# Attention and routed experts on one core: values stored by key, weights loaded matrix by matrix, and key transfers shared between two queues

### What is the reference?

```python
q = (x @ Wq + bq).reshape(B, S, H, hd).transpose(0, 2, 1, 3)     # k and v alike
scores = jnp.einsum('bhqd,bhkd->bhqk', q, k) * scale
allowed = (j <= i) & (i - j < WINDOW)
attn = jax.nn.softmax(jnp.where(allowed, scores, NEG_INF), axis=-1)
out = jnp.einsum('bhqk,bhkd->bhqd', attn, v)
x = _layernorm(x + out.transpose(0, 2, 1, 3).reshape(B, S, D) @ Wo + bo)
logits = xf @ gate_w
top_w, top_idx = jax.lax.top_k(logits, 2)
h = jax.nn.gelu(jnp.einsum('td,edf->tef', xf, w1) + b1, approximate=False)
y = jnp.einsum('tef,efd->ted', h, w2) + b2
x = _layernorm(x + jnp.einsum('ted,te->td', y, combine))
```

### What does the change do?

- The values are stored in DRAM by key: for each block of 32 keys, and each half of the heads, with all blocks of one key side by side. The store of a half quad is 4 transfers, and the gather of a half quad is still 2, now with one run of 8 blocks for each partition.
- In SyncE's list the two stores stand together, then the gather of the first half; the gather of the second half comes in the next quad, behind the keys. x is loaded after another wait.
- Three of a quad's six key transfers are issued from ScalarE's queue.
- Weights are loaded a matrix at a time, one or two a quad in quads 0 to 13, and split in steps that follow them; before, they came as two matrices of two experts at once in quads 1 to 4.
- Some masks, the bias parts and the output biases of the experts are made by another engine or in another step.

```diff
-SPLIT_FROM, SPLIT_EVERY = 3 * QT, 2
+PIECE_QUAD = [0, 1, 2, 3, 4, 5, 5, 6, 7, 8, 9, 9, 10, 11, 12, 13]
+SPLIT_STEP = [QT * q + 10 + 2 * (q in PIECE_QUAD[:k]) for k, q in enumerate(PIECE_QUAD)]
...
-        vwin = nc.dram_tensor("vwin", (2, WINDOW + QS, 2 * VC), FP32, kind="Internal").ap()
+        vwin = nc.dram_tensor("vwin", (2, 2, WINDOW, 1 + QT * NJ, VC), FP32, kind="Internal").ap()
...
             def load_x(g):
                 if 0 <= g < QUADS:
-                    reach(sp, proj_full, QT * (g - 2))
+                    reach(sp, v_full, 2 * (g - 2))
...
                     for part, have in enumerate((0, 0, 1)):
-                        for l in range(GL):
+                        for l in range(1):
...
             def spread_v(g, h):
...
-                    sp.dma_start(vwin[p, r:r + QS // 2, :].rearrange("(n t) c -> t n c", n=QT // 2),
-                                 v_nat[:, p, h * QT // 2:(h + 1) * QT // 2, :]).then_inc(vwin_out[p][h], 16)
+                    for n in range(h * QT // 2, (h + 1) * QT // 2):
+                        for b in range(2):
+                            sp.dma_start(vwin[p, b, :, 1 + n * NJ:1 + (n + 1) * NJ, :].rearrange("k j c -> j k c"),
+                                         v_nat[:, p, n, b * VC:(b + 1) * VC]).then_inc(vwin_out[p][h], 16)
 
             def gather_v(g, h):
...
-                        sp.dma_start(VB[64 * b:64 * b + 64, p, b, m:m + QT * NJ // 2, :],
-                                     view(vwin[p, r:r + 2 * WINDOW, b * VC:(b + 1) * VC], [[WINDOW * 2 * VC, QT * NJ // 2], [1, VC]])).then_inc(vb_in[p][h], 16)
+                        first = vwin[p, b, :, h * many:(h + 1) * many, :]
+                        keys = bass.AP(tensor=first.tensor, offset=first.offset, ap=[[VC, 2], [(1 + QT * NJ) * VC, WINDOW], [1, many * VC]])
+                        sp.dma_start(VB[64 * b:64 * b + 64, p, b, h * many:(h + 1) * many, :], keys).then_inc(vb_in[p][h], 16)
...
             for g in range(QUADS):
                 spread_k(g + 1)
+                if g:
+                    gather_v(g, 1)
                 load_x(g + 2)
                 spread_q(g + 1)
-                for h in range(2):
-                    spread_v(g + 1, h)
-                    gather_v(g + 1, h)
-                if g == 5:
+                spread_v(g + 1, 0)
+                spread_v(g + 1, 1)
+                gather_v(g + 1, 0)
+                for k, quad in enumerate(PIECE_QUAD):
+                    if quad == g:
+                        e, n = k // 2, k % 2
+                        sp.dma_start(wall_words[:, e, n * F:(n + 1) * F], (w1, w2)[n][:, e, :]).then_inc(w_in[k], 16)
+                if g == 2:
...
-                if 1 <= g <= NE // 2:
-                    e = 2 * (g - 1)
-                    for n, w in enumerate((w1, w2)):
-                        sp.dma_start(wall_words[:, e:e + 2, n * F:(n + 1) * F], w[:, e:e + 2, :]).then_inc(w_in[g - 1], 16)
...
+            def spread_k_upper(g):
+                if 0 <= g < QUADS:
+                    act.wait_ge(k_split, g + 1)
+                    act.wait_ge(km_zero[g % 2], 1)
+                    reach(act, scores_full, 2 * QT * (g - 1))
+                    for part, have in enumerate((0, 0, 1)):
+                        r = MR + part * GL * HD + HD
+                        act.dma_start(KM[r:r + HD, g % 2, 1, :, WINDOW:], k_nat[GH * HD:, g % 2, have, :]).then_inc(km_in[g % 2], 16)
...
                 exps(s, 0)
                 split_of(s)
                 if s == FIRST:
-                    hot_even()
+                    spread_k_upper(0)
                 exps(s, 1)
+                if s >= 0 and s % QT == 1:
+                    spread_k_upper(s // QT + 1)
                 split_high(s)
```

More of the change, by code:

```diff
@@ L253, in build @@
         masks_odd = sem("masks_odd")
+        masks_odd_pool = sem("masks_odd_pool")
         xT_in = [sem(f"xT_in_{n}") for n in range(3)]
@@ L305, in build @@
         pos_done = sem("pos_done")
-        w_in = [sem(f"w_in_{n}") for n in range(NE // 2)]
+        w_in = [sem(f"w_in_{n}") for n in range(2 * NE)]
         b1_in = sem("b1_in")
@@ L433, in spread_v @@
                 if 0 <= g < QUADS:
-                    p, r = g % 2, WINDOW + h * QS // 2
+                    p = g % 2
                     reach(sp, v_done, 2 * g + h + 1)
@@ L437, in spread_v @@
                         reach(sp, vb_in[p][n], 32 * (g // 2))
-                    sp.dma_start(vwin[p, r:r + QS // 2, :].rearrange("(n t) c -> t n c", n=QT // 2),
-                                 v_nat[:, p, h * QT // 2:(h + 1) * QT // 2, :]).then_inc(vwin_out[p][h], 16)
+                    for n in range(h * QT // 2, (h + 1) * QT // 2):
+                        for b in range(2):
+                            sp.dma_start(vwin[p, b, :, 1 + n * NJ:1 + (n + 1) * NJ, :].rearrange("k j c -> j k c"),
+                                         v_nat[:, p, n, b * VC:(b + 1) * VC]).then_inc(vwin_out[p][h], 16)
             def gather_v(g, h):
                 if 0 <= g < QUADS:
-                    p, m, r = g % 2, h * QT * NJ // 2, h * QS // 2
-                    reach(sp, vwin_out[p][h], 16 * (g // 2 + 1))
+                    p, many = g % 2, QT * NJ // 2
+                    reach(sp, vwin_out[p][h], 64 * (g // 2 + 1))
                     reach(sp, pv_full, 2 * QT * (g - 1))
                     for b in range(2):
-                        sp.dma_start(VB[64 * b:64 * b + 64, p, b, m:m + QT * NJ // 2, :],
-                                     view(vwin[p, r:r + 2 * WINDOW, b * VC:(b + 1) * VC], [[WINDOW * 2 * VC, QT * NJ // 2], [1, VC]])).then_inc(vb_in[p][h], 16)
+                        first = vwin[p, b, :, h * many:(h + 1) * many, :]
+                        keys = bass.AP(tensor=first.tensor, offset=first.offset, ap=[[VC, 2], [(1 + QT * NJ) * VC, WINDOW], [1, many * VC]])
+                        sp.dma_start(VB[64 * b:64 * b + 64, p, b, h * many:(h + 1) * many, :], keys).then_inc(vb_in[p][h], 16)
             sp.wait_ge(zeroed, ZEROED)
             for p in range(2):
-                sp.dma_start(vwin[p, 0:WINDOW, :], padrow[0:WINDOW, :, :].rearrange("t n c -> t (n c)")[:, 0:2 * VC]).then_inc(vpad_out, 16)
+                sp.dma_start(vwin[p, :, :, 0, :].rearrange("b k c -> k b c"), padrow[0:WINDOW, :, 0:VC]).then_inc(vpad_out, 16)
             spread_k(0)
@@ L457, in _ @@
             sp.wait_ge(vb_zero, 1)
-            for h in range(2):
-                spread_v(0, h)
-                gather_v(0, h)
+            spread_v(0, 0)
+            spread_v(0, 1)
+            gather_v(0, 0)
+            gather_v(0, 1)
             for g in range(QUADS):
                 spread_k(g + 1)
+                if g:
+                    gather_v(g, 1)
                 load_x(g + 2)
                 spread_q(g + 1)
-                for h in range(2):
-                    spread_v(g + 1, h)
-                    gather_v(g + 1, h)
-                if g == 5:
+                spread_v(g + 1, 0)
[6 more added lines that the diff above has]
+                if g == 2:
                     sp.dma_start(b1_all, b1).then_inc(b1_in, 16)
@@ L472, in _ @@
                         sp.dma_start(b2raw[row:row + 1, :, :], b2.rearrange("(a e) d -> a e d", a=1)).then_inc(b2_in, 16)
+                if g == 3:
                     sp.dma_start(xs[NE * REGION:NE * REGION + NT, :].rearrange("(n p) c -> p n c", p=P), padrow[:, :, :]).then_inc(tail_out, 16)
-                if 1 <= g <= NE // 2:
-                    e = 2 * (g - 1)
-                    for n, w in enumerate((w1, w2)):
-                        sp.dma_start(wall_words[:, e:e + 2, n * F:(n + 1) * F], w[:, e:e + 2, :]).then_inc(w_in[g - 1], 16)
             sp.wait_ge(pad_done, 1)
@@ L485, in _ @@
             sp.wait_ge(w_lo, 2 * NE)
-            sp.wait_ge(b2_done, 2)
+            sp.wait_ge(b2_done, 3)
             def load_rows(s):
@@ L551, in _ @@
             pool.wait_ge(km_zero[1], 1)
[L552 to L555, removed]
             pool.wait_ge(qhot_in, 16)
             for gh in range(GH):
-                nc.gpsimd.tensor_copy(*hot_groups(1, gh, gh + 1)).then_inc(masks_odd, 1)
-                pool.wait_ge(masks_odd, H + gh + 1)
+                nc.gpsimd.tensor_copy(*hot_groups(1, gh, gh + 1)).then_inc(masks_odd_pool, 1)
+                pool.wait_ge(masks_odd_pool, gh + 1)
+            pool.wait_ge(kmask_in, 16)
+            for h in range(H // 2, H):
+                nc.gpsimd.tensor_copy(*mask_heads(1, h, h + 1)).then_inc(masks_odd_pool, 1)
+                pool.wait_ge(masks_odd_pool, GH + h - H // 2 + 1)
             def root_of(k):
@@ L619, in _ @@
             act.wait_ge(kmask_in, 16)
[L620 to L624, removed]
+            nc.scalar.copy(*mask_heads(0, H - 4, H)).then_inc(masks_even, 1)
+            def spread_k_upper(g):
[6 more added lines that the diff above has]
+                        act.dma_start(KM[r:r + HD, g % 2, 1, :, WINDOW:], k_nat[GH * HD:, g % 2, have, :]).then_inc(km_in[g % 2], 16)
```

(39 more changed lines are left out.)

### What did one profiled run look like?

One profiled execution on the slowest core, in us unless ns is written; L12 is line 12 of the kernel. 1 busy time (PEld: TensorE's weight loads), 2 busy tenths in 40 slices (PEclk: granted clock), 3 DMA queues, 4 the chain that ended last, 5 costly groups with the idle time before them and its releaser, 6 DMA issues.

```text
span 777.2 us, 26335 instructions
## 1 busy us (share of the span) xinstructions
PE 618.2 (80%) x10193; PEld 443.4 (57%) x10193; DVE 485.0 (62%) x1459; ACT 386.9 (50%) x919; POOL 350.1 (45%) x366
## 2 busy tenths in 40 slices
PE   4799688798898898687875198888888898884895
PEld 2466455555555555454543088777777887773332
DVE  4656556566556667455565576776776767672675
ACT  5456455464546644243331166555465564652475
POOL 9400034243333433544356335555555555655564
PEclk9999899898889999797976599999999999998899
DMA  5666677874456655453311566676667666761685
GB/s 101 138 130 142 154 163 126 166 134 112 106 118 117 131 119 107 107 117 81 91 43 43 165 235 220 209 239 216 219 230 235 210 218 211 242 215 39 201 257 168
DMA packets 125825, 121.90 MB, mean 157 GB/s; under 512 B 45873, under 2 KB 104308, under 8 KB 125702
## 3 DMA queue, kind: packets, MB, share of 16 engines
q1 hardware_dynamic: 115814, 102.48, 49.7%
q0 software_dynamic: 8640, 17.06, 7.3%
q10 hardware_dynamic: 1248, 0.68, 0.3%
HBM read 40.68 MB, written 28.12 MB: 89 GB/s over the span
## 4 chain that ended last, share of the span: by engine, by line
PE 42%; SPq 20%; issue 14%; another core or an unknown queue 8%; DMA 6%; DVE 5%; ACT 3%; POOL 2%; ACTq 0%; POOLq 0%; DVEq 0%
PE pT L1120 9%; PE pO L1138 8%; SPq L497 6%; PE pS L1110 5%; SPq L500 4%; SPq L493 4%; PE pS L1126 4%; SPq L490 4%; PE pC L1076 3%; DMA area<-zs 2%; PE pC L1069 2%; PE pM L1149 2%; PE pC L1066 2%; DMA E<-xs 2%
## 5 line engine op out<-in xcount | busy, mean ns | idle before, releaser
L595 POOL DMA_INDIRECT zs<-E,dst x142 | 147.8, 1041 | 130.5 <-ACT E L719 97.8
L574 POOL DMA_INDIRECT xs<-Y,pos x128 | 125.3, 979 | 165.3 <-PE pS L1110 124.8
L665 ACT COPY PT<-pT 128x512 f32<-128x512 f32 x128 | 74.7, 586 | 121.6 <-PE pT L1120 99.3
L1229 PE MATMUL pO<-area 128*128 128x128 f16 x1704 | 116.0, 220 | 12.1 <-issue 11.9
L1229 PEld LDWEIGHTS pO<-area 128*128 128x128 f16 x1704 | 102.4, 98 | 18.0 <-issue 17.1
L814 DVE TENSOR_REDUCE nmax<-pS 128x8 bf16<-128x512 f32 x128 | 87.6, 686 | 36.4 <-PE pS L1110 27.9
L1138 PEld LDWEIGHTS pO<-VB,PT 128*32 128x32 f32 x4096 | 58.7, 117 | 89.7 <-issue 86.0
L1138 PE MATMUL pO<-VB,PT 128*32 128x18 f32 x4096 | 78.8, 192 | 31.7 <-issue 30.1
L1120 PE MATMUL pT<-ident,E 128*128 128x128 f32 x512 | 93.7, 310 | 0.1
L1017 DVE SCALAR_TENSOR_TENSOR area<-VB,area 128x1024 f16<-128x1024 f32 x71 | 87.0, 1225 | 2.4
L1015 DVE TENSOR_SCALAR area<-VB 128x1024 f16<-128x1024 f32 x71 | 54.4, 766 | 48.0 <-ACT VB L730 44.9
(11 more groups left out here) (181 smaller groups left out, 1058.7 us busy)
## 6 DMA issues: line engine op xcount, KB each, us to landing
area<-wall SPq DMA_DIRECT2D x71, 546.0 KB
E<-xs SPq DMA_DIRECT2D x71, 132.0 KB
VB<-vwin SPq DMA_DIRECT2D x64, 144.0 KB
area<-zs SPq DMA_DIRECT2D x16, 512.0 KB, 4.5
area<-k_nat SPq DMA_DIRECT2D x96, 64.0 KB
Q<-q_nat SPq DMA_DIRECT2D x48, 128.0 KB
vwin<-v_nat SPq DMA_DIRECT2D x32, 144.0 KB
xT<-xT_in_dram SPq DMA_DIRECT2D x16, 256.0 KB
```

Source lines behind the costliest of these rows:

```text
L574: nc.gpsimd.indirect_dma_start(xs, bass.IndirectOffsetOnAxis(ap=pos[:, c, t:t + 1], axis=0), Y[:, t, 0:ROW], None).then_inc(rows_out[t % B ...
L595: nc.gpsimd.indirect_dma_start(zs, bass.IndirectOffsetOnAxis(ap=dst[:, u, n:n + 1], axis=0), zrow[:, v, n, :], None, bounds_check=TOPK * T ...
L1229: last = nc.tensor.matmul(o, hp[:, v, c, n * P:(n + 1) * P], wts2[:, part, c, :], start=False, stop=(c == FC - 1 and part == 0 and hp is Hl))
```

### How fast was the old version?

| | before |
|---|---|
| median of 3 runs | 775.35 us (774.97 to 778.79) |
| the profiled execution's own time, and its span | 779.0 us, 777.2 us |
| mean granted TensorE clock | 0.914 |
| busy: PE, PE weight load, DVE, ACT, POOL | 80%, 57%, 62%, 50%, 45% |
| DMA up to 400 us | 76079 packets, 48.55 MB, 40163 of them under 512 B |
| SyncE's queue waited for `vwin<-v_nat` in line 447 | 82.9 us in 25 waits |
| issues by SyncE's queue | `VB<-vwin` x64, `area<-k_nat` x96, `Q<-q_nat` x48, `vwin<-v_nat` x32 |

### Did it help?

Change in run time: +13.0%.

The changed kernel takes 876.44 us (median of 10 runs, 873.07 to 879.67) against 775.16 us for the kernel before on the same chip (10 runs). The ratio is 1.130, 95% interval 1.125 to 1.134: the kernel became 13% slower, where the forecast was 755 us.

A forecast was written before the change was run, and what follows sets the result against it. TensorE, with holes, was taken to set the attention's pace. Savings of 5 us (quad 2's hole), 11 us (other "issue" idle) and 4 us (clock) made 20 us: 775 to 755 us, 8 times in 10 between 738 and 773.

The forecast's parts named there:

- counted pieces: Values' store and gather in the attention: about 2,560 pieces per quad become 1,280, the gather's fewer and larger, the store's doubled.
- Holes of "issue": TensorE's 48 us idle without semaphore in the attention, likely late instructions beside busy DMA engines; a third counted as saved.
- 11 us: Attention: what a third of TensorE's 48 us of "issue" idle gives back beyond the hole of quad 2.
- 4 us of clock: Attention: granted clock given back to TensorE, 4 us by estimate.
- The hole in front of the third quad: Quad 2: key transfers start only at 71.3 us, behind two value round-trip waits; moving them saves 5 us.
- ScalarE's issues: Attention: key issues shared with ScalarE cost about 2 us of issuing per quad, mostly hidden in its idle time.
- The slower side: First half's value gather, behind both stores, stops TensorE 1 us in 16 quads, holes stay: 786 us; slower given 0.12.

### Why was the prediction wrong?

**The measured outcome and its cause.** The kernel went from 775 to 876 us, 13% slower, because the new value gather runs on few DMA engines. Its read pattern is 2 x 32 x 576 elements: 3 packets were under way at a time (median) where the old gather had 15, and a gather of half a quad took 9.0 us for 2.2. The DMA engines made 2.4 updates to the semaphores for each of its transfers, where the old gather had 12.1. TensorE waited 80.9 us for it in 19 waits, and granted clock went with it (0.74 for 1.00 from 30 to 54 us). With only that gather cut into twice as many transfers, each with 32 outermost, the same bytes in the same packets at the same place in the queue took 2.7 us, with 12.5 updates for each transfer; TensorE's wait was 1.0 us and the kernel took 806 us (1.035 of the kernel before, from 1.130). That is about 73 of the 101 us. The Trainium skill has the rule in "DMA: Bandwidth & Descriptors", section "Why a DMA increments its semaphore by 16 and not by 1": the slowest dimension of each pattern sets how many of the 16 engines share a transfer. The counts of updates and of packets and this run agree.

**The step that failed.** The forecast counted pieces, 2,560 per quad down to 1,280, and took that for relief of the DMA engines; that each transfer might take longer stood in its sum with nothing. It read the number and size of the packets from the diff and passed over the `[VC, 2]` that stands first in the new pattern, and the `"k j c -> j k c"` that puts a 4 first in the store's. Both were in view. The number of packets did fall, from 76,079 up to 400 us to 54,896 up to 500 us (48.55 MB each, over the longer attention), and so did the DMA share (0.59 to 0.43 from 30 to 54 us). But 128 packets nearly one after another took longer than 1,024 spread wide.

**Holes of "issue" were put down to small packets.** The forecast took TensorE's idle time without a releaser in the profile for instructions that arrive late behind busy DMA engines, and wanted 11 us of it back beside one hole, and 4 us of clock. Two things were wrong. Before the value matmuls the holes did not follow the packets: with the gather's 32,768 small packets replaced by 4,096 large ones that land in time, TensorE still lost 29.6 us there, where it had lost 28.6. And with gather and store both on more engines, storing by key took 1.020 of the kernel before, no better than storing by token with the rest of the change (1.022). So neither the 11 us nor the 4 us came. What makes these holes stays open; no run here tells. Before the scores the holes were no "issue" at all: the four longest of the five in the kernel before (10.8 of 11.1 us) end within 0.2 us of the last recorded arrival on the semaphores of the query transfers.

**The hole in front of the third quad.** The forecast put it down to the keys, which stand in SyncE's list behind two waits for the values; it took the keys' landing at 78.2 us for the end of the wait, though TensorE went on only at 82.8. The queries stand behind the keys and x in the same list, and their last recorded arrival is at 82.73 us. SyncE's issues of both, and TensorE's restart, in the kernel before:
```profile
67.91 3.99 SPq L421 DMA_DIRECT2D area<-k_nat  x6
...
73.25 1.89 SPq L430 DMA_DIRECT2D Q<-q_nat  x3
...
82.82 0.62 PE L1110 MATMUL pS<-area,Q 112*32 112x128 f16 x16 [5.58 <-issue]
```
So the order of the list was rightly blamed, but the transfer that ended the wait was the queries'. With the values by token, the new order and all keys on SyncE, TensorE still waits there, in three holes instead of one (from 52 to 90 us: total, times, longest):
```profile
PE pS L1128 <- issue: 4.7, 3, 2.0
```
All three stand before the scores; the two longest again end 0.1 us behind the queries' last arrival. So 4.7 us replaced 5.6, and this kernel took 777.7 us, 0.998 of the one before (0.994 to 1.003): the 5 us of the forecast do not show.

**ScalarE's issues were called mostly hidden.** The forecast gave about 2 us of issuing per quad no weight. Issuing half of the key transfers from ScalarE costs 1.3% when it is the only change to the kernel before (789.6 us; 1.007 to 1.019), some 10 us or 0.6 us a quad. Taking it out of the changed kernel with values by token brings 797.5 down to 777.7 us, about 2.4% (from two sets of runs). ScalarE was busy only half of its time. But three issues of 0.62 us each stand in its queue between an exponential and the copy that TensorE needs next, which came 0.4 us later at the median; and TensorE's waits before the scores grew from 11.1 to 17.0 us, the long ones ending with the arrival of queries or keys. How much each gives was not taken apart.

**The slower side.** The forecast named a late gather, behind both stores, with 1 us lost a quad and 786 us. The wait was found where it was looked for, but a late issue was not the cause: in the same place, with more DMA engines, the gather is in time (1.0 us of waits). And by-key storing alone, in the old order with each gather right behind its store, was slower still (932.6 us in one run), since SyncE's list then stood still until each slow store had landed, with the keys behind it.

The sum that the runs give, in parts of the kernel before: the gather on few engines about 9.5% (1.130 to 1.035), the stores on few engines 1 to 1.5% (1.035 to 1.020, at the edge of the noise), ScalarE's issues 1.3 to 2.4%, and the rest of the change (the order of the list, the weights in pieces, the moved masks and biases) nothing measurable.

### What carries over to other kernels?

Before costing a transfer by bytes and packets, read the first size of both of its patterns: a 2 or a 4 there left most DMA engines out of it here, and cutting the gather so that 32 stood first was worth far more than the saving in packets. When an engine waits for a DMA while the DMA share falls, count how many packets are under way at a time, and the updates to the semaphore for each transfer. When a wait has no releaser in the profile, look at the last arrival on every semaphore that the instruction needs: that gave the queries here, which the forecast had not thought of. And an issue put on another engine's queue is not free because that engine is half idle: it delays what stands behind it there, and has to be tried by itself.

### What did the runs show of the hardware?

- 128 packets of 2,304 B on a pattern that begins with 2 took 9.0 us (median; 6.7 at least), the same packets on patterns that begin with 32 took 2.7 us (1.9 at least), and the same values as 1,024 packets of 288 B on a pattern that begins with 64 took 2.2 us. The single packets had medians of 95 and 115 ns for 2,304 B, and of 19 ns for 288 B.
- Updates by DMA engines to the semaphore, for each transfer: 12.1 for the gather that begins with 64, 12.5 for the one with 32, 2.4 for the one with 2; 10.8 for the store that begins with 128, 10.4 for the one with 32, 4.0 for the one with 4.
- TensorE's scores went on within 0.2 us of the last recorded arrival of the query transfers in four waits of 0.7 to 5.6 us that the profile lists as "issue".
- Stores with 4 outermost took 1.07 us of issue each on average in the changed kernel (median 0.62, 24 of 128 over 1.5 us), the stores of the kernel before 0.49 us (median 0.37, none over 1.4): SyncE stood in the issuing itself. Two slow ones and a usual one in the changed kernel's chain:
```profile
163.20 1.91 SPq L442
...
165.15 2.49 SPq L442
...
199.53 0.52 SPq L442
```
